# Second cross attention: single-bank score maxima taken out by ScalarE and folded by VectorE in bf16

**Trace summary.** The page is one execution under the profiler, slowest core; times in us unless marked ns, Lnnn a source line. Parts: engine busy times, 40 slices in busy tenths (PEclk is TensorE's granted clock), DMA queues, the critical chain, the costliest instruction groups (busy, mean ns, idle before and its releaser), DMA issues. The chain is left out here.

```text
span 3073.9 us, 38967 instructions
## 1 busy us (share of the span) xinstructions
PE 2586.8 (84%) x15252; PEld 906.6 (29%) x15252; DVE 2293.7 (75%) x3010; ACT 1593.1 (52%) x1749; POOL 73.5 (2%) x115
## 2 busy tenths in 40 slices
PE   5588888888888986889999999999999995199707
PEld 4111111111111112563343333334333332122205
DVE  4899999999999901536798998999899864265283
ACT  3867777777777794224444444444444452133302
POOL 3000000000000000001000000000000000000000
PEclk7579999999999998899999999999999997566858
DMA  7300000000000001103100000000000001200001
GB/s 164 108 1 1 1 1 1 1 1 1 1 1 1 1 1 42 55 1 111 61 1 1 26 23 4 22 26 1 4 22 27 4 4 37 67 1 1 10 0 35
DMA packets 42109, 67.08 MB, mean 22 GB/s; under 512 B 8135, under 2 KB 29618, under 8 KB 40424
## 3 DMA queue, kind: packets, MB, share of 16 engines
q1 hardware_dynamic: 38536, 49.24, 5.2%
q0 software_dynamic: 2816, 14.03, 1.6%
q10 hardware_dynamic: 576, 1.33, 0.2%
HBM read 44.55 MB, written 19.95 MB: 21 GB/s over the span
## 5 line engine op out<-in xcount | busy, mean ns | idle before, releaser
L812 ACT ACTIVATE probs<-bank 128x1024 f32<-128x1024 f32 (+1 forms) x816 | 788.1, 1021 | 232.2 <-PE bank L678 231.3
L778 DVE TENSOR_REDUCE cmax<-bank 128x1 f32<-128x493 f32 (+1 forms) x973 | 844.0, 920 | 63.0 <-PE bank L666 39.1
L1723 ACT ACTIVATE probs<-scores,pen 128x1024 f32<-128x1024 f32 (+1 forms) x408 | 454.6, 1114 | 519.6 <-PE scores L1538 491.8
L1633 DVE TENSOR_REDUCE cmax<-maxps 128x2 f32<-128x986 f32 (+1 forms) x563 | 497.9, 907 | 44.7 <-PE maxps L1518 43.2
L1652 DVE TENSOR_TENSOR sums<-sums,probs 128x1024 f32<-128x1024 f32 (+1 forms) x400 | 485.7, 1214 | 53.5 <-ACT probs L1723 51.0
L666 PE MATMUL bank<-K,Q 50*128 50x493 bf16 x1456 | 385.1, 384 | 87.4 <-DVE cmax L778 76.1
L1553 PE MATMUL scores<-probs,Vs 128*64 128x512 f32 (+1 forms) x1632 | 450.3, 631 | 1.2 <-ACT probs L1723 1.2
L690 PE MATMUL bank<-probs,V 128*9 128x512 f32 (+1 forms) x3264 | 435.1, 605 | 6.6 <-ACT Oraw L791 6.0
L678 PE MATMUL bank<-Q,K 50*128 50x512 bf16 (+1 forms) x1632 | 358.0, 386 | 11.3 <-ACT probs L812 8.2
L666 PEld LDWEIGHTS bank<-K,Q 50*128 50x128 bf16 x1456 | 94.4, 93 | 571.8 <-DVE cmax L778 548.8
L1535 PE MATMUL scores<-qH,kH 64*128 64x512 f32 x816 | 236.4, 541 | 2.7 <-DMA shift<-negmT 2.7
(11 more groups left out here) (273 smaller groups left out, 2163.6 us busy)
## 6 DMA issues: line engine op xcount, KB each, us to landing
v_dram<-probs SPq DMA_DIRECT2D x12, 768.0 KB, 3.9
K<-k_parts_dram SPq DMA_DIRECT2D x36, 200.1 KB
Vs<-v_dram POOLq DMA_DIRECT2D x3, 1664.0 KB, 6.9
Vs<-v_dram POOLq DMA_DIRECT2D x3, 1600.0 KB, 6.5
e_w<-in_L_ffn_w SPq DMA_DIRECT2D x16, 256.0 KB, 5.5
ctx_sb<-in_ctx SPq DMA_DIRECT2D x1, 2400.0 KB
ctx_sb<-in_ctx SPq DMA_DIRECT2D x12, 192.0 KB, 6.8
k_parts_dram<-k_parts SPq DMA_DIRECT2D x6, 384.0 KB, 9.0
```

The costliest lines, as they stand in the source:

```text
L778: nc.vector.tensor_reduce(cmax[:, u % 2, n:n + w], mp[:, bank_of(k):bank_of(k) + w, 0:MW], AX.X, ALU.max).then_inc(maxed, 1)
L812: nc.scalar.activation(probs[0:kn, T0 % 2, 2 * b:2 * b + 2, :], sp2[0:kn, n % 2, :, :], ACT.Exp, scale=scale).then_inc(probs_ready, 1)
L1633: nc.vector.tensor_reduce(cmax[:, u % 2, n:n + w], mp[:, b:b + w, 0:MW], AX.X, ALU.max).then_inc(maxed, 1)
L1723: nc.scalar.activation(probs[0:kn, T0 % PROBS, :, :], sp2[0:kn, T0 % 2, :, :], ACT.Exp, bias=T["pen"][0:kn, 1, t:t + 1], scale=scale).then ...
```

**Old kernel.**

| | before |
|---|---|
| median of 3 runs | 3072.34 us |
| profiled execution: its time | 3076.0 us |
| profiled execution: its span | 3073.9 us |
| PE busy | 2586.8 us (84%) |
| DVE busy | 2293.7 us (75%) |
| ACT busy | 1593.1 us (52%) |
| granted TensorE clock, mean | 0.896 |

**Task.**

```python
def _L1_xattn_ref(x, context, mask, W_q, W_k, W_v, W_o, b_o):
    q = (x @ W_q).reshape(b, n, HEADS, dh)          # dh = 64
    k = (context @ W_k).reshape(b, j, HEADS, dh)
    v = (context @ W_v).reshape(b, j, HEADS, dh)
    sim = einsum('bihd,bjhd->bhij', q, k) * scale
    sim = where(mask[:, None, None, :], sim, max_neg)
    attn = softmax(sim, axis=-1)
    out = einsum('bhij,bjhd->bihd', attn, v).reshape(b, n, INNER)
    return out @ W_o + b_o
```

**Change tried.** ScalarE copies most one-block jobs (those with n % 8 < 6, in units 1 to 7) out of PSUM as bf16. The first such block for each n % 8 goes straight to `kept`, where it opens a running maximum; later ones go to `taken`, a ring of two, and VectorE folds them into `kept`. VectorE does nothing for an opening job. At the end of a unit's maxima VectorE folds `kept` from 494 to 248 to 124 columns and reduces it into six further columns of `cmax`, which is now 112 columns wide and is set to a very low number first. TensorE waits for the copy where the job two back is copied. Blocks are 494 wide in place of 493.

```diff
L1633 DVE TENSOR_REDUCE cmax<-maxps 128x1 f32<-128x493 f32 x294 | 194.4, 661 | 19.5 <-PE maxps L1518 18.8
...
L756 DVE TENSOR_TENSOR probs<-probs,copies 128x988 bf16<-128x988 bf16 x72 | 48.3, 671 | 6.2 <-ACT copies L803 1.3 -1360,8 +1360,9 L1633 DVE TENSOR_REDUCE cmax<-maxps 128x1 f32<-128x493 f32 x294 | 194.4, 661 | 19.5 <-PE maxps L1518 18.8
...
L756 DVE TENSOR_TENSOR probs<-probs,copies 128x988 bf16<-128x988 bf16 x72 | 48.3, 671 | 6.2 <-ACT copies L803 1.3
 
     m = Mem(nc)
     qH, qL, q16, shift1, ones1, ctxTc, wk = T["qH"], T["qL"], T["q16"], T["shift1"], T["ones1"], T["ctxTc"], T["wk1"]
-    MW = -(-CTX // NC)
+    MW = 494
     NM = 8 * NC
+    FOLDED = 6
     TILES = NU1 * KT
     PROBS = 3
     scale = float(HD1) ** -0.5
L1633 DVE TENSOR_REDUCE cmax<-maxps 128x1 f32<-128x493 f32 x294 | 194.4, 661 | 19.5 <-PE maxps L1518 18.8
...
L756 DVE TENSOR_TENSOR probs<-probs,copies 128x988 bf16<-128x988 bf16 x72 | 48.3, 671 | 6.2 <-ACT copies L803 1.3 -1371,7 +1372,7 L1633 DVE TENSOR_REDUCE cmax<-maxps 128x1 f32<-128x493 f32 x294 | 194.4, 661 | 19.5 <-PE maxps L1518 18.8
...
L756 DVE TENSOR_TENSOR probs<-probs,copies 128x988 bf16<-128x988 bf16 x72 | 48.3, 671 | 6.2 <-ACT copies L803 1.3
     Vs = m.sb("Vs1", [P, KT, P])
     probs = m.sb("probs1", [P, PROBS, 2, HALF])
     sums = m.sb("sums1", [P, 2, HALF])
-    cmax = m.sb("cmax1", [P, 2, NM])
+    cmax = m.sb("cmax1", [P, 2, NM + 8])
     negm = m.sb("negm1", [P, 2, 8])
     negmT = m.sb("negmT1", [8, 2, P], BF16)
     tot = m.sb("total1", [P, HALF])
L1633 DVE TENSOR_REDUCE cmax<-maxps 128x1 f32<-128x493 f32 x294 | 194.4, 661 | 19.5 <-PE maxps L1518 18.8
...
L756 DVE TENSOR_TENSOR probs<-probs,copies 128x988 bf16<-128x988 bf16 x72 | 48.3, 671 | 6.2 <-ACT copies L803 1.3 -1381,6 +1382,8 L1633 DVE TENSOR_REDUCE cmax<-maxps 128x1 f32<-128x493 f32 x294 | 194.4, 661 | 19.5 <-PE maxps L1518 18.8
...
L756 DVE TENSOR_TENSOR probs<-probs,copies 128x988 bf16<-128x988 bf16 x72 | 48.3, 671 | 6.2 <-ACT copies L803 1.3
     ctx_sb = m.sb("ctx1_rows", [P, CTX_RING, 4, CD])
     ctxT = Ost[0:CD, :, :]
     wv = m.sb("wv1", [CD, H1 * HD1])
+    kept = ctx_sb[:].rearrange("p r t d -> p (r t d)").bitcast(BF16)[:, 0:FOLDED * MW].rearrange("p (n k) -> p n k", k=MW)
+    taken = m.sb("taken1", [P, 2, MW], BF16)
     later = probs[:].rearrange("p r i q -> p (r i q)").rearrange("p (s h k) -> p s h k", s=2, h=PR1 - 1)
     bank = m.ps("scores1", [P, 5, HALF])
     sp2 = bank[:, 0:4, :].rearrange("p (s i) q -> p s i q", i=2)
L1633 DVE TENSOR_REDUCE cmax<-maxps 128x1 f32<-128x493 f32 x294 | 194.4, 661 | 19.5 <-PE maxps L1518 18.8
...
L756 DVE TENSOR_TENSOR probs<-probs,copies 128x988 bf16<-128x988 bf16 x72 | 48.3, 671 | 6.2 <-ACT copies L803 1.3 -1403,6 +1406,9 L1633 DVE TENSOR_REDUCE cmax<-maxps 128x1 f32<-128x493 f32 x294 | 194.4, 661 | 19.5 <-PE maxps L1518 18.8
...
L756 DVE TENSOR_TENSOR probs<-probs,copies 128x988 bf16<-128x988 bf16 x72 | 48.3, 671 | 6.2 <-ACT copies L803 1.3
     recip = m.sem("a1_recip")
     o_stored = [m.sem(f"a1_o_stored{i}") for i in range(2)]
     own = m.sem("a1_vector_chain")
+    copied = m.sem("a1_maxima_copied")
+    kept_free = m.sem("a1_kept_free")
+    started = m.sem("a1_cmax_started")
     ctx_loaded = [m.sem(f"a1_ctx_loaded{i}") for i in range(CTX_RING)]
     wv_loaded = m.sem("a1_wv_loaded")
     transposed = m.sem("a1_ctx_transposed")
L1633 DVE TENSOR_REDUCE cmax<-maxps 128x1 f32<-128x493 f32 x294 | 194.4, 661 | 19.5 <-PE maxps L1518 18.8
...
L756 DVE TENSOR_TENSOR probs<-probs,copies 128x988 bf16<-128x988 bf16 x72 | 48.3, 671 | 6.2 <-ACT copies L803 1.3 -1480,6 +1486,18 L1633 DVE TENSOR_REDUCE cmax<-maxps 128x1 f32<-128x493 f32 x294 | 194.4, 661 | 19.5 <-PE maxps L1518 18.8
...
L756 DVE TENSOR_TENSOR probs<-probs,copies 128x988 bf16<-128x988 bf16 x72 | 48.3, 671 | 6.2 <-ACT copies L803 1.3
     key_job = {c: k for k, (kind, c, _, _) in enumerate(JOBS) if kind == "key"}
     shift_job = {u: k for k, (kind, u, _, _) in enumerate(JOBS) if kind == "shift"}
     total_job = {u: k for k, (kind, u, _, _) in enumerate(JOBS) if kind == "total"}
+
+    folds, opens = {}, {}
+    for k, (kind, u, n, w) in enumerate(JOBS):
+        if kind == "max" and u >= 1 and w == 1 and n % 8 < FOLDED:
+            if (u, n % 8) in opens.values():
+                folds[k] = len(folds)
+            else:
+                opens[k] = (u, n % 8)
+    copies = sorted(list(folds) + list(opens))
+    copy_of = {k: n for n, k in enumerate(copies)}
+    fold_job = {n: k for k, n in folds.items()}
+    counted = [sum(1 for j in range(k + 1) if j not in opens) for k in range(len(JOBS))]
     last_max = {u: k for k, (kind, u, _, _) in enumerate(JOBS) if kind == "max"}
     key_tiles = {T0: [c for k, (kind, c, _, _) in enumerate(JOBS[(until[T0 - 1] if T0 else prelude):until[T0]]) if kind == "key"]
                  for T0 in range(TILES)}
L1633 DVE TENSOR_REDUCE cmax<-maxps 128x1 f32<-128x493 f32 x294 | 194.4, 661 | 19.5 <-PE maxps L1518 18.8
...
L756 DVE TENSOR_TENSOR probs<-probs,copies 128x988 bf16<-128x988 bf16 x72 | 48.3, 671 | 6.2 <-ACT copies L803 1.3 -1490,8 +1508,10 L1633 DVE TENSOR_REDUCE cmax<-maxps 128x1 f32<-128x493 f32 x294 | 194.4, 661 | 19.5 <-PE maxps L1518 18.8
...
L756 DVE TENSOR_TENSOR probs<-probs,copies 128x988 bf16<-128x988 bf16 x72 | 48.3, 671 | 6.2 <-ACT copies L803 1.3
 
                 kind, u, n0, w = JOBS[k]
                 b = bank_of(k)
-                if k >= 2:
-                    pe.wait_ge(maxed, k - 1)
+                if k - 2 in copy_of:
+                    pe.wait_ge(copied, copy_of[k - 2] + 1)
+                elif k >= 2:
+                    pe.wait_ge(maxed, counted[k - 2])
                 if kind == "shift":
                     pe.wait_ge(negm_ready, u + 1)
                     nc.tensor.transpose(mp[0:8, b, 0:P], negm[:, u % 2, :], T["ident"][:]).then_inc(mscored, 1)
L1633 DVE TENSOR_REDUCE cmax<-maxps 128x1 f32<-128x493 f32 x294 | 194.4, 661 | 19.5 <-PE maxps L1518 18.8
...
L756 DVE TENSOR_TENSOR probs<-probs,copies 128x988 bf16<-128x988 bf16 x72 | 48.3, 671 | 6.2 <-ACT copies L803 1.3 -1524,7 +1544,7 L1633 DVE TENSOR_REDUCE cmax<-maxps 128x1 f32<-128x493 f32 x294 | 194.4, 661 | 19.5 <-PE maxps L1518 18.8
...
L756 DVE TENSOR_TENSOR probs<-probs,copies 128x988 bf16<-128x988 bf16 x72 | 48.3, 671 | 6.2 <-ACT copies L803 1.3
                 u, t = divmod(T0, KT)
                 p, f = divmod(u, 2)
                 if t % 4 == 0:
-                    pe.wait_ge(maxed, key_job[NC * p + t // 4] + 1)
+                    pe.wait_ge(maxed, counted[key_job[NC * p + t // 4]])
                 if T0 >= 2:
                     pe.wait_ge(probs_ready, T0 - 1)
                 q = slice(f * HALF, (f + 1) * HALF)
L1633 DVE TENSOR_REDUCE cmax<-maxps 128x1 f32<-128x493 f32 x294 | 194.4, 661 | 19.5 <-PE maxps L1518 18.8
...
L756 DVE TENSOR_TENSOR probs<-probs,copies 128x988 bf16<-128x988 bf16 x72 | 48.3, 671 | 6.2 <-ACT copies L803 1.3 -1608,6 +1628,17 L1633 DVE TENSOR_REDUCE cmax<-maxps 128x1 f32<-128x493 f32 x294 | 194.4, 661 | 19.5 <-PE maxps L1518 18.8
...
L756 DVE TENSOR_TENSOR probs<-probs,copies 128x988 bf16<-128x988 bf16 x72 | 48.3, 671 | 6.2 <-ACT copies L803 1.3
             def job(k):
                 kind, u, n, w = JOBS[k]
                 b = bank_of(k)
+                if kind == "max" and n == 0:
+                    nc.vector.memset(cmax[:, u % 2, :], -BIG).then_inc(started, 1)
+                    dve.wait_ge(started, u + 1)
+                if k in opens:
+                    return
+                if k in folds:
+                    dve.wait_ge(copied, copy_of[k] + 1)
+                    nc.vector.tensor_tensor(kept[:, n % 8, :], kept[:, n % 8, :], taken[:, folds[k] % 2, :], ALU.max).then_inc(maxed, 1)
+                    return
+                if k - 1 in opens:
+                    dve.wait_ge(maxed, counted[k - 1])
                 dve.wait_ge(mscored, k + 1)
                 if kind == "shift":
                     if u >= 2:
L1633 DVE TENSOR_REDUCE cmax<-maxps 128x1 f32<-128x493 f32 x294 | 194.4, 661 | 19.5 <-PE maxps L1518 18.8
...
L756 DVE TENSOR_TENSOR probs<-probs,copies 128x988 bf16<-128x988 bf16 x72 | 48.3, 671 | 6.2 <-ACT copies L803 1.3 -1617,7 +1648,7 L1633 DVE TENSOR_REDUCE cmax<-maxps 128x1 f32<-128x493 f32 x294 | 194.4, 661 | 19.5 <-PE maxps L1518 18.8
...
L756 DVE TENSOR_TENSOR probs<-probs,copies 128x988 bf16<-128x988 bf16 x72 | 48.3, 671 | 6.2 <-ACT copies L803 1.3
                     dve.sem_inc(maxed, 1)
                 elif kind == "total":
                     nc.vector.tensor_copy(tot[:], mp[:, b, :]).then_inc(maxed, 1)
-                    dve.wait_ge(maxed, k + 1)
+                    dve.wait_ge(maxed, counted[k])
                     chain.link(nc.vector.reciprocal(tot[:], tot[:]))
                     dve.wait_ge(acc_copied, u + 1)
                     nc.vector.tensor_tensor(out_half(u), out_half(u), tot[:], ALU.mult).then_inc(recip, 1)
```

(28 more changed lines are left out.)

**Effect.** The edit cost 0.96% of the run time.

The changed kernel takes 3099.11 us (median of 4 runs, 3096.36 to 3113.99) against 3071.06 us for the kernel before beside it. The ratio is 1.0096 with a 95% interval of 1.0072 to 1.012: 28 to 29 us slower, where 21 us faster had been forecast. (The two rows that stand at the head of each block of the diff are no part of the change.)

What follows compares the result with a forecast made beforehand. The prediction took TensorE and VectorE to bound the stage together. Relief returning 38 us, less 17 us for the end-of-unit reduction, made it 21 us faster, 3051 us, with a range of 3020 to 3092.

Steps and rivals of the forecast that it cites:

- TensorE and VectorE bound the stage together: In the changed stage, both engines were taken as the bound: TensorE busy 192 and VectorE 183 of each 200 us.
- The prediction's other reading: TensorE's weight loads in the stage wait 168.6 us for cmax, mostly hidden behind matmuls still running.
- VectorE loses about 49 us of work net: On VectorE, openings save 28 us and folds 38, while the work added in 7 units costs 17.
- Relief returns 38 us of TensorE's idle time: TensorE idles some 40 us of the stage, more hidden in stretched matmuls; less VectorE work returns 38 us.
- The unit end is on the path outright, 17 us: The end-of-unit reduction delays the transpose of negm, which already waits 17.3 us in 8 times; it adds 17 us.
- VectorE absorbs most of the waits of folds for copies: Copies in a tile's first half stand behind a 1.1 us exponential; VectorE absorbs most fold waits, one tile in four.
- The strongest way to the other side, 3095 us: Fold waits, about 1 us in 50 places, eat the relief; 17 us at unit ends and more remain; slower 0.27 overall.

**Why the prediction was wrong.**

**What the kernel does around the change.** The stage works through 8 units (a pair of heads and half of the queries), each of 51 tiles. A tile is one step over up to 128 keys: scores, exponential, weighing, and up to three jobs, most of them maxima for the next unit. The shift of the next unit's exponentials comes from VectorE's maxima. TensorE transposes it (`negm`) in order, among its own matmuls. The change lets ScalarE copy most one-block jobs out of PSUM; the first copies open six running maxima, VectorE folds the later ones into them, and at the end of a unit it reduces the six to columns of `cmax` (the unit end). "The stage" below is the time from its first to its last exponential, in one profiled execution: 1057.1 us before, 1082.3 after.

**The main cause.** The three operations at the end of each unit's maxima stand between the last block and a transpose for which TensorE already waits. Adding only them to the kernel before, with no block taken from VectorE, gave 3099 us, ratio 1.009, as slow as the whole change (3099 us, 1.0096). Taking only them from the changed kernel gave 3070.7 us, ratio 0.9994. TensorE's wait before the eight transposes went from 17.3 to 33.4 us with the change and back to 15.8 without them.

Point by point:

- *TensorE and VectorE bound the stage together.* Wrong, and this carried the error. VectorE's busy time of 183 in 200 us was read as a second bound. An ordinary tile takes 2.25 or 2.45 us before, after (with ScalarE's added copies), and with VectorE relieved by 66 us, and TensorE has no idle time in it: TensorE sets it. The prediction's other reading, that the weight loads' 168.6 us of waits for `cmax` are mostly hidden behind matmuls, was right: TensorE was idle only 36.6 us in the whole stage.
- *VectorE loses about 49 us of work net.* Right. The prices of the instructions held (fold 0.412 us against 0.41, copy 0.58 against 0.6, unit end 0.934 + 0.548 + 0.928 against 0.93 + 0.54 + 0.92), as did the counts (42 openings, 159 folds against 150).
- *Relief returns 38 us of TensorE's idle time.* **This step failed.** Of the 40 us of idle time that the prediction had (36.6 by the trace), 17.3 were the waits for `negm`, the first of them just ahead of the stage. The prediction used them twice, as idle time that relief returns and as the wait that the unit end lengthens. Relief hardly shortens them: they were still 15.8 us without the unit end, with every fold in place. With the unit end taken out and the folds ahead of a tile's addition reduced directly again, what was left of the relief was worth 14 us (3058.4 against 3072.9 us), and TensorE's idle time fell by 4.9 us, to 31.7. In the kernel before, with the one-bank reductions halved, 66 us of relief gave 19 to 20 us and took 7.3 us of the idle time.
- *The unit end is on the path outright, 17 us.* The mechanism was right, the size short. The transposes' waits grew by 16.1 us, but the whole unit end cost 27.5 us of the stage with the early folds in place and 24.0 without. Behind the longer wait the matmuls run at a lower clock: in one tile pair the granted clock was 0.67, and 1.00 without the unit end.
- *VectorE absorbs most of the waits of folds for copies.* Right as to most, but the sum put the rest at nothing. The folds waited 53.0 us in all. 41 of the 159 stand ahead of the tile's addition (the early folds). With those reduced directly again, the folds' waits fell to 10.7 us and the stage was 14.8 us shorter, or 11.3 in the kernel without a unit end. The openings had kept their places in both.
- *The strongest way to the other side, 3095 us.* It named both mechanisms that came true and missed the measured 3099 by 4 us. The nearness is in part luck: it let fold waits of some 50 us eat a relief of 38, where they cost 11 to 15 us and the relief was 14, and it had the unit end at 17 us and a little more. And 3095 lay outside the stated range, which ended at 3092.

Forecast and measured, term by term, in us of the stage: relief -38 against -13.6, early folds 0 against +11.3, unit end +17 against +27.5; sum -21 against +25.2. The measured terms are differences of single executions in one order of taking the parts, and another order moves a term by some 3.5 us. The relief's missing 24 us are the largest error. The relief that there was and the early folds nearly cancel, so what makes the changed kernel slower than the one before is the unit end.

What stays open: moving the same three operations ahead of the last maxima, in a kernel without early folds, still gave 3081.6 us (ratio 1.0031). Part of that may be its 39 extra direct reductions. How much of the unit end's 24 to 28 us is the lower clock and how much the wait was not told apart by a run.

**What to carry to other kernels.**

An engine that is 92% busy is no bound if the other engine's tiles are equally long with and without its relief: lay the times of single tiles side by side, and count as recoverable only the idle time that this relief shortens, here 7 of 37 us for 66 us of relief. (The kernel gained 20, as TensorE also ran less at half clock.) Before moving work into a summary at the end of a loop, look who waits for the summary: here 2.6 us of VectorE's time, seven times over and with a lower clock behind it, cost 24 to 28 us and outweighed 42 vanished and 159 cheaper reductions. Where a copy by one engine feeds a fold by another, place the fold behind the work that others need, since it waits for all that the copier does first.

**What was not expected of the hardware.**

The clock made a wait dearer than its length. TensorE in unit 3, kernel before, in three stretches: ahead of the wait for `negm`, with the wait, and behind it; then the same after. The columns are the length in us, the busy time of TensorE's matmuls, its weight loads, VectorE, ScalarE and GpSimd with their counts, the granted clock, and the DMA share and rate.
```profile
2024.00:2035.70 11.70, 11.58 (x68) 4.89 (x67) 11.11 (x13) 4.99 (x6) 0.51 (x1) 1.00 0.00 1
2035.70:2040.20 4.50, 2.37 (x14) 0.85 (x12) 3.68 (x7) 1.08 (x1) 0.00 (x0) 1.00 0.00 0
2040.20:2043.60 3.40, 3.40 (x14) 1.15 (x12) 2.33 (x2) 1.11 (x1) 0.00 (x0) 0.51 0.23 83
```
```profile
2035.00:2046.50 11.50, 11.23 (x67) 4.88 (x67) 10.31 (x13) 6.70 (x8) 0.51 (x1) 1.00 0.00 0
2046.50:2052.80 6.30, 1.54 (x8) 0.30 (x6) 5.81 (x8) 1.11 (x1) 0.00 (x0) 0.88 0.00 1
2052.80:2058.10 5.30, 5.28 (x19) 2.17 (x19) 2.86 (x4) 1.11 (x1) 0.00 (x0) 0.50 0.15 53
```
Both kernels fall to half of the full clock, 1.2 GHz of 2.4. By the trace's clock records the kernel before falls at 2040.24 us, 1.0 us behind the start of the transpose, for 3.4 us; the kernel after falls at 2051.30, 1.5 us before its wait ends, for 6.8 us, of which 5.3 are matmuls. The records have 48.1 us at the lower level in the stage before, 55.6 after, and 28.7 in the changed kernel without its unit end. Half of the 26.9 us between the last two, 13 us, is an upper estimate of what the clock cost there, beside 17.6 us of longer waits; the stage grew by 27.5.

The length of a wait doesn't settle it. Without the unit end, six of the seven waits in the stage last 2.26 or 2.27 us, and the clock fell behind the three at the ends of units 1, 3 and 5 and not behind those of 2, 4 and 6. With VectorE relieved by 66 us and nothing else changed, up to 12 of the 20 us gained are by the same estimate the clock's (48.1 to 23.9 us at the lower level).

The Trainium skill, page "TensorE: Matmul & The Clock Gate", Part 1, says that the clock is gated by how busy the engine has been recently; the trace agrees, as these drops stand within the idle stretches or right behind them.
